# Routing of a two-layer expert network: the shared product behind the last count, counting by a scan and three products, the shared store in the expert stage

**Trace summary.** The page is one execution under the profiler, slowest core; times in us unless marked ns, Lnnn a source line. Parts: engine busy times, 40 slices in busy tenths (PEclk is TensorE's granted clock), DMA queues, the critical chain, the costliest instruction groups (busy, mean ns, idle before and its releaser), DMA issues. The chain is left out here.

```text
span 2293.9 us, 34642 instructions
## 1 busy us (share of the span) xinstructions
PE 2076.7 (91%) x12848; PEld 1072.9 (47%) x12848; DVE 1331.1 (58%) x2170; ACT 1222.6 (53%) x1714; POOL 624.9 (27%) x305
## 2 busy tenths in 40 slices
PE   7799999999998599996669999999999889699993
PEld 5322322322323499995413333333333256599993
DVE  6588888888886322223677887887877341111114
ACT  4499889899896111111307766766767721233331
POOL 2466666666563201111310000000000024222221
PEclk9899999999999599998759999999999965799997
DMA  8512121212111756664610000000000051566663
GB/s 257 177 60 80 48 94 51 90 45 93 49 49 43 256 170 233 216 212 131 163 42 8 8 15 8 15 8 9 14 8 1 1 190 56 175 184 184 183 184 103
DMA packets 116239, 224.40 MB, mean 98 GB/s; under 512 B 15369, under 2 KB 81802, under 8 KB 110058
## 3 DMA queue, kind: packets, MB, share of 16 engines
q1 hardware_dynamic: 100058, 203.13, 26.5%
q0 software_dynamic: 11232, 14.47, 3.6%
q10 hardware_dynamic: 4784, 4.59, 0.6%
HBM read 153.30 MB, written 68.34 MB: 97 GB/s over the span
## 5 line engine op out<-in xcount | busy, mean ns | idle before, releaser
L975 DVE TENSOR_SCALAR arena<-psum 128x1024 f32<-128x1024 f32 x416 | 493.0, 1220 | 118.4 <-PE psum L939 118.4
L1270 ACT ACTIVATE arena<-psum 128x512 f32<-128x512 f32 x832 | 435.2, 602 | 232.1 <-PE psum L1178 231.6
L1205 DVE TENSOR_REDUCE arena<-psum 128x1 f32<-128x802 f32 (+1 forms) x512 | 481.8, 986 | 126.3 <-PE psum L1148 124.7
L842 POOL TENSOR_TENSOR arena<-arena 128x2048 f32<-128x2048 f32 x112 | 402.6, 3600 | 229.3 <-DVE arena L975 229.3
L891 PE MATMUL psum<-arena 128*32 128x512 f32 x3328 | 400.8, 598 | 2.7 <-ACT arena L1006 2.5
L1006 ACT ACTIVATE arena<-arena 128x2048 f32<-128x2048 f32 x208 | 383.7, 1896 | 1.0 <-POOL arena L842 1.0
L1716 PE MATMUL psum<-arena 128*128 128x128 f32 x2720 | 318.1, 277 | 4.3 <-DVE arena L1796 3.5
L1716 PEld LDWEIGHTS psum<-arena 128*128 128x128 f32 x2720 | 317.1, 194 | 8.8 <-issue 4.6
L1148 PE MATMUL psum<-arena 99*128 99x512 bf16 (+2 forms) x1024 | 275.2, 352 | 30.6 <-DVE arena L1205 16.0
L1178 PE MATMUL psum<-arena 102*128 102x512 bf16 x832 | 268.6, 387 | 5.0 <-ACT arena L1270 3.1
L939 PE MATMUL psum<-arena 96*128 96x512 bf16 x832 | 225.2, 385 | 11.0 <-DMA arena<-q_parts 9.9
(11 more groups left out here) (183 smaller groups left out, 1365.2 us busy)
## 6 DMA issues: line engine op xcount, KB each, us to landing
arena<-in_w SPq DMA_DIRECT2D x55, 1024.0 KB, 5.0
arena<-in_w SPq DMA_DIRECT2D x23, 2048.0 KB, 7.7
sorted_in<-xnT SPq DMA_DIRECT2D x64, 512.0 KB, 5.1
arena<-q_parts SPq DMA_DIRECT2D x192, 64.0 KB, 2.2
arena<-k_parts SPq DMA_DIRECT2D x24, 416.0 KB, 8.0
arena<-sorted_in SPq DMA_DIRECT2D x62, 129.0 KB, 2.1
q_parts<-arena SPq DMA_DIRECT2D x24, 256.0 KB, 2.2
k_parts<-arena SPq DMA_DIRECT2D x12, 416.0 KB, 5.6
```

The costliest lines, as they stand in the source:

```text
L842: pool.tensor_tensor(unit(ering, place(c, v, NE)), p, p, ALU.mult).then_inc(squared_pool, 1)
L975: dve.tensor_scalar(unit(pring, place(c, v, NN))[:, 2 * QC * (i % 2):2 * QC * (i % 2 + 1)], pair(i), 1.0, 1.0, ALU.add, ALU.max).then_inc( ...
L1205: dve.tensor_reduce(mx2[:, m // 2, m % 2:m % 2 + 1], slot[k][:, 0:hi - lo], AX.X, ALU.max).then_inc(mread, 1)
L1270: act.activation(ring[:, i % NW, :], b.bank[i % NS1][:, :], ACT.Exp).then_inc(exped, 1)
```

**Timings so far.**

| what | us |
|---|---|
| median of 3 runs (lowest to highest) | 2295.71 (2295.21 to 2298.41) |
| the profiled execution: its time, its span | 2295.66, 2293.9 |
| first routing: its first instruction; end of its last scatter's issue; first instruction of the experts | 734.31; 789.61; 793.90 |
| second routing: its first instruction; first transpose of the experts | 1851.61; 1968.91 |
| end of the last scatter-add's issue; first load of `acc` in the combine | 2260.75; 2266.66 |
| busy over the span: TensorE, VectorE, ScalarE, GpSimd | 2076.7, 1331.1, 1222.6, 624.9 |

**Task.**

```python
def _L0_ffn_ref(hidden_states, router_w, router_b, w1, w2):       # 8 experts, each token to one
    logits = x @ router_w + router_b
    route = jax.nn.softmax(logits, axis=1)
    max_prob = jnp.max(route, axis=1, keepdims=True)
    max_ind = jnp.argmax(route, axis=1)
    for e in range(num_experts):
        h = x @ w1[e]
        a, g = jnp.split(h, 2, axis=1)
        y = jax.nn.silu(a) * g @ w2[e]
        out = jnp.where((max_ind == e)[:, None], y, out)
    out = out * max_prob
...
def _L1_ffn_ref(x, W1, b1, W2, b2, gate_W, shared_W, shared_b, gamma, beta):   # each token to two
    probs = jax.nn.softmax(flat @ gate_W, axis=-1)
    topk_w, topk_idx = jax.lax.top_k(probs, TOP_K)
    topk_w = topk_w / topk_w.sum(axis=-1, keepdims=True)
    combine = (jax.nn.one_hot(topk_idx, n_exp, dtype=flat.dtype) * topk_w[..., None]).sum(axis=1)
    out = 0.5 * jax.nn.gelu(flat @ shared_W + shared_b, approximate=False)
    for e in range(n_exp):
        h = jax.nn.gelu(flat @ W1[e] + b1[e], approximate=False)
        out = out + combine[:, e:e + 1] * (h @ W2[e] + b2[e])
    mean = out.mean(axis=-1, keepdims=True)
    ...
x = x + _L0_xattn_ref(_layernorm(x), ...)
x = x + _L0_ffn_ref(_layernorm(x), ...)
x = x + _L1_xattn_ref(_layernorm(x), ...)
x = x + _L1_ffn_ref(_layernorm(x), ...)
```

**Modification.** The shared product leaves the chunk loop and runs for all four chunks behind the last count, so all four turned chunks are kept; its bias is added by VectorE on the way out of PSUM, and there are four banks for it. Counting takes a running sum over the token tiles (a scan on VectorE, with the tile index innermost), a carry of earlier chunks, and three products instead of one for each tile and each earlier chunk. The Gelu, the halving and the store of the shared rows move into the expert stage, where GpSimd issues the store in four parts ahead of its scatter-adds. The loads of `acc` for the combine are issued at the end of the expert stage.

```diff
-PE_ROUTE = (("T", 0), ("S", 0), ("T", 1), ("S", 1), ("N", 0), ("Sh", 0), ("T", 2), ("N", 1), ("S", 2), ("Sh", 1),
-            ("T", 3), ("N", 2), ("S", 3), ("Sh", 2), ("N", 3), ("Sh", 3))
-
-
-ACT_ROUTE = (("N", 0), ("T", 0), ("N", 1), ("T", 1), ("E", 0), ("N", 2), ("T", 2), ("E", 1), ("Sh", 0), ("N", 3),
-             ("T", 3), ("E", 2), ("Sh", 1), ("E", 3), ("Sh", 2), ("Sh", 3))
+PE_ROUTE = (("T", 0), ("S", 0), ("T", 1), ("S", 1), ("N", 0), ("T", 2), ("N", 1), ("S", 2), ("T", 3), ("N", 2),
+            ("S", 3), ("N", 3))
+
+
+ACT_ROUTE = (("N", 0), ("T", 0), ("N", 1), ("T", 1), ("E", 0), ("N", 2), ("T", 2), ("E", 1), ("N", 3), ("T", 3),
+             ("E", 2), ("E", 3))
...
+    if l == 1:
+        b.shared = b.carve([P, NT, D])
+    b.expert_at = b.used
     xall = b.carve([P, top * NT, ROW])
-    xnT = [b.xnT, b.carve([P, DC, QC])]
-    shared = b.carve([P, NT, D])
+    xnT = [b.xnT] + [b.carve([P, DC, QC]) for _ in range(3 if l else 1)]
...
-    shared_b = b.carve([1, D])
+    shared_b = b.carve([P, 2, D])
...
-    onehot = b.carve([P, NCH, A, E])
-    part = b.carve([P, NCH, E])
-    hits = b.carve([P, A, E])
+    onehot = b.carve([P, NCH, E, A])
+    upto = b.carve([P, E, A])
+    open_sum = b.carve([P, E, A])
+    carry = b.carve([P, NCH, E])
+    above = b.carve([P, P])
+    hits = b.carve([P, E, A])
...
     def ranks(c):
         return b.bank[6 + c % 2][:, 64:64 + A * E]
+
+    def share_bank(c, half):
+        return b.bank[(4, 0)[c % 2] + half]
 
     with nc.Block() as block:
         @block.sync
...
             sp.dma_start(iota_t, io["iota"][0:1, 0:T].to_broadcast([P, T])).then_inc(loaded, 16)
             if l == 0:
                 sp.dma_start(gate_b, io["gate_bias"].rearrange("(a n) -> a n", a=1)).then_inc(loaded, 16)
-                sp.dma_start(b.acc[0][0:S, :].rearrange("(t p) d -> p t d", p=P), b.x[:, :, :]).then_inc(initial, 16)
+                sp.dma_start(b.acc[0][0:S, :].rearrange("(t p) d -> p t d", p=P), b.x[:, :, :]).then_inc(b.initial, 16)
             else:
                 sp.dma_start(shared_w, io["shared_w"].rearrange("(c p) n -> p c n", p=P)).then_inc(loaded, 16)
-                sp.dma_start(shared_b, io["shared_b"].rearrange("(a n) -> a n", a=1)).then_inc(loaded, 16)
+                for half in range(2):
+                    sp.dma_start(shared_b[:, half], io["shared_b"].rearrange("(a n) -> a n", a=1).to_broadcast([P, D])
+                                 ).then_inc(loaded, 16)
             load_resident(sp, b, io, l)
             sp.wait_ge(named, 2)
             for t in range(2):
                 load_up(sp, b, io, l, t)
-            if l == 1:
-                sp.wait_ge(halved, 1)
-                sp.dma_start(b.acc[1][0:S, :].rearrange("(t p) d -> p t d", p=P), shared).then_inc(initial, 16)
-            sp.wait_ge(initial, 16)
+            if l == 0:
+                sp.wait_ge(b.initial, 16)
             sp.wait_ge(loaded, LOADS)
 
...
             def copy_turned(c):
                 for kk in range(DC):
                     act.wait_ge(turned, DC * c + kk + 1)
-                    if c >= 2:
-                        act.wait_ge(logit, c - 1)
-                        if l == 1:
-                            act.wait_ge(shares, 2 * (c - 1))
-                    act.activation(xnT[c % 2][:, kk, :], b.bank[kk][:, :], ACT.Copy).then_inc(copied, 1)
-
-            def shared_copy(c):
-
-                for half in range(2):
-                    act.wait_ge(shares, 2 * c + half + 1)
-                    act.activation(shared[:, c * TC + 2 * half:c * TC + 2 * half + 2, :],
-                                   b.bank[4 + half].rearrange("p (j d) -> p j d", j=2), ACT.Copy
-                                   ).then_inc(shared_out, 1)
+                    if c >= NT_RING:
+                        act.wait_ge(logit, c - NT_RING + 1)
+                    act.activation(xnT[c % NT_RING][:, kk, :], b.bank[kk][:, :], ACT.Copy).then_inc(copied, 1)
 
...
-            run = {"N": lambda c: norm_scalar(act, b, c, s), "T": copy_turned, "E": gate_exp, "Sh": shared_copy}
+            run = {"N": lambda c: norm_scalar(act, b, c, s), "T": copy_turned, "E": gate_exp}
             for step, c in ACT_ROUTE:
-                if l == 1 or step != "Sh":
-                    run[step](c)
-            if l == 1:
-                act.wait_ge(shared_out, 2 * NCH)
-                act.activation(shared[:, :, :], shared[:, :, :], ACT.Gelu).then_inc(active, 1)
+                run[step](c)
 
...
             def share(c):
 
                 for half in range(2):
-                    if c >= 1:
-                        pe.wait_ge(shared_out, 2 * (c - 1) + half + 1)
+                    bank = share_bank(c, half)
+                    if c >= 2:
+                        pe.wait_ge(shared_out, 2 * (c - 2) + half + 1)
+                    elif c == 1:
+                        pe.wait_ge(copied, DC * NCH)
                     for j in range(2 * half, 2 * half + 2):
-                        out = b.bank[4 + half][:, (j % 2) * D:(j % 2 + 1) * D]
+                        out = bank[:, (j % 2) * D:(j % 2 + 1) * D]
                         for kk in range(DC):
-                            pe.matmul(out, xnT[c % 2][:, kk, j * P:(j + 1) * P], shared_w[:, kk, :], start=(kk == 0),
-                                      stop=False)
-                        mm = pe.matmul(out, b.ones[0:1, :], shared_b, start=False, stop=True)
+                            mm = pe.matmul(out, xnT[c][:, kk, j * P:(j + 1) * P], shared_w[:, kk, :],
+                                           start=(kk == 0), stop=(kk == DC - 1))
                     mm.then_inc(shares, 1)
 
             def number(c):
 
+                if c == 0:
+                    pe.wait_ge(prepared, 3)
                 pe.wait_ge(onehots, c + 1)
                 if c >= 2:
                     pe.wait_ge(numbered, c - 1)
-                out = ranks(c).rearrange("p (a e) -> p a e", e=E)
-                pe.matmul(out, b.tri[:, :], onehot[:, c], start=True, stop=False)
-                for a in range(A - 1):
-                    mm = pe.matmul(out[:, a + 1:A, :], b.ones[:, :],
-                                   onehot[:, c, a:a + 1, :].to_broadcast([P, A - 1 - a, E]), start=False,
-                                   stop=(c == 0 and a == A - 2))
-                for o in range(c):
-                    if o == c - 1:
-                        pe.wait_ge(parted, c)
-                    mm = pe.matmul(out, b.ones[:, :], part[:, o:o + 1, :].to_broadcast([P, A, E]), start=False,
-                                   stop=(o == c - 1))
-                mm.then_inc(ranked, 1)
-
-            run = {"T": turn, "S": score, "N": number, "Sh": share}
+                out = ranks(c)
+                pe.matmul(out, above, onehot[:, c].rearrange("p e a -> p (e a)"), start=True, stop=False)
+                if c >= 1:
+                    pe.wait_ge(carried, c)
+                    pe.matmul(out.rearrange("p (e a) -> p e a", a=A), b.ones[:, :],
+                              carry[:, c - 1].rearrange("p (e a) -> p e a", a=1).to_broadcast([P, E, A]),
+                              start=False, stop=False)
+                pe.wait_ge(summed, c + 1)
+                pe.matmul(out, b.ones[:, :], upto.rearrange("p e a -> p (e a)"), start=False, stop=True
+                          ).then_inc(ranked, 1)
+
+            run = {"T": turn, "S": score, "N": number}
             for step, c in PE_ROUTE:
-                if l == 1 or step != "Sh":
-                    run[step](c)
-            pe.wait_ge(parted, NCH)
+                run[step](c)
+            pe.wait_ge(carried, NCH)
             pe.wait_ge(numbered, NCH)
-            for c in range(NCH):
-                mm = pe.matmul(SPARE, b.ones[:, :], part[:, c, :], start=(c == 0), stop=(c == NCH - 1))
-            mm.then_inc(totals, 1)
+            pe.matmul(SPARE, b.ones[:, :], carry[:, NCH - 1, :], start=True, stop=True).then_inc(totals, 1)
+            if l == 1:
+                for c in range(NCH):
+                    share(c)
 
...
+
+            pool.memset(open_sum[:, :, 1:A], 1.0).then_inc(prepared, 1)
+            pool.memset(open_sum[:, :, 0:1], 0.0).then_inc(prepared, 1)
+            pool.tensor_tensor(above, b.tri[:, :], b.ones[:, :], ALU.subtract).then_inc(prepared, 1)
 
             def copy(c):
 
...
                                       ALU.subtract).then_inc(shifted, 1)
                 link(dve.tensor_copy(at_f[:, c], best_at[:, of_chunk(c), 0:top].rearrange("p t r -> p r t")))
                 dve.tensor_tensor(onehot[:, c],
-                                  at_f[:, c].rearrange("p r (t a) -> p (r t) a", a=1).to_broadcast([P, A, E]),
-                                  iota_e.rearrange("p (a e) -> p a e", a=1).to_broadcast([P, A, E]),
+                                  at_f[:, c].rearrange("p r (a t) -> p a (r t)", a=1).to_broadcast([P, E, A]),
```

(76 more changed lines are left out.)

**Outcome.** New time over old: 0.9764, so faster.

The changed kernel takes 2241.44 us (median of 4 runs, 2239.93 to 2245.31) against 2295.81 us before, 54.4 us less: ratio 0.9764, 95% interval 0.9747 to 0.9781. The profiled execution took 2242.65 us.

A forecast was written before the change was run, and what follows sets the result against it. The prediction took TensorE's program order to bound the second routing, with GpSimd's scatters setting its end after the change. Sum: 2295.7 - 47 - 4 - 2 + 3 = about 2246 us, range 2239 to 2258.

The forecast's parts named there:

- the largest term: Second routing: 47 us gained by moving the four shared blocks behind the last count, experts transposing first near 1922.
- the pace of the scatters on GpSimd: Second routing after the change: a scatter every 1.27 us, 32 and two row copies ending near 1914, set the end.
- TensorE's program order sets the time: Second routing: each chunk's shared product, about 13 us a block, stands between one count and the next at 1.2 GHz.
- the removed work: Second routing: bias products and most counting products dropped from TensorE, 3.10 us a chunk.
- The clock: Moved shared product: clock rises within the first 6 us, so 17 to 20 us; if it stays low, gain some 12 us smaller.
- The counting: First routing: fewer counting passes, about 1 us a chunk, 4 us gained; second routing starts its scatters 2.5 us earlier.
- 6 instead of 14: First routing: number of counting passes after the change against before, about 1 us a chunk.
- four products: Shared product in the second routing: four products take 2.05 us, the pace used per token tile.
- The end: Last loads no longer wait for the stage boundary, 5.9 us after the last scatter-add's issue: 2 us gained.
- The store: Expert stage: the 2 MB store of shared rows competes with the experts' weight loads, 2 to 4 us lost.

**Why the prediction was right, and where it was wrong.**

The time came out as predicted (2246 forecast, range 2239 to 2258, 2241.4 measured), and most terms of the sum were near in size. The cause that it named for the largest term was wrong. The size of that term held because it was worked out from the pace of the scatters on GpSimd, which sets the end once TensorE is fast enough. That TensorE became fast enough came from another part of the change, to which the forecast gave no price; in this the forecast was lucky.

- **"TensorE's program order sets the time": the step that failed.** The forecast took 47 us, in the second routing, from moving the four blocks of the shared product behind the last count. The stage did shrink by 46.6 us (117.30 to 70.74, from its first instruction to the experts' first transpose), but not by the move: with the blocks put back between the counts and the rest of the change kept, the kernel took 2242.5 us and the stage 71.4 us. With the blocks moved (and the store in the experts), but counting and bias product as before, the kernel took 2287.8 us, and only 4.2 us of the 46.6 were left: the blocks then ended 15 us later after the stage's start than in the kernel before (109.1 us against 94.0), and what followed them in the stage took 19 us less (4.0 against 23.3), because Gelu, halving and store had left it.
- **The main cause is the bias product of one row that the change takes out of TensorE.** Taken out of the kernel before, with VectorE adding the bias and nothing else changed, it gave 41 us of the 54 (ratio 0.9821, stage 117.30 to 80.55 us). Put back into the changed kernel it cost 29.9 us of the stage (2270.8 us in all); with the same bias as a product of 128 rows the kernel took 2240.9 us, as without any. It cost by its own time, and above all by the clock: as long as these products stood in the blocks, a token tile took 3.15 us at a granted clock of 0.50; with products of 128 rows in their place the clock rose to full and a tile took 1.30 us; without any it rose too and a tile took about 0.88 us (48 matmul rows in 10.52 us, four a tile). The forecast named the bias product among the removed work and gave it no price of its own.
- **The clock.** The forecast of 17 to 20 us for the moved product with a rising clock came close (16 us). The rise was expected because the clock had risen in the experts' dense products. It is owed to the missing bias product: in one piece behind the last count, with the one-row product, the blocks ran 50 us at 0.50.
- **Why the order costs nothing once the clock rises.** With the blocks between the counts they take 3.7 to 5.4 us, and they bring a higher clock to the turns (transposes of a chunk) and scores around them (a turn 1.10 us instead of 1.97). Then 32 scatters at 1.27 us on GpSimd set the end in either order. That limit the forecast named rightly: the experts' first transpose was forecast 70 us after the stage's start and came after 70.7. It holds with the new counting: with the old one and the blocks behind the last count, the blocks ended 7.0 us behind the last scatter, and TensorE set the end.
- **The counting** was sized at 4 us for the first routing and 2.5 us ahead of the first scatter of the second. It measured 5.3 us and 7.75 us (old counting put back: 2253.0 us), because in the second it also delays the totals and the start of the shared product (57.7 us after the stage's start instead of 46.0). The forecast's "6 instead of 14" passes hold for the fourth chunk of the first routing only: the trace shows 8, 10, 12 and 14 before, and 4, 6, 6 and 6 after. Its "four products" in 2.05 us are four matmul rows, which are two fp32 products; neither reading changes the sum. Against the kernel before, the first scatter of the second routing came only 1.5 us earlier (20.9 us after the stage's start instead of 22.4): the first score now waits 1.64 us, where it waited 0.69, and the wait ends with the load of the bias, which now goes to all 128 partitions.
- **The end**: 2 us forecast for the earlier loads, 3.7 measured. They are issued at 2212.28, and the last stage, which starts at 2216.3, finds its rows there. From the last scatter-add's issue to the end it takes 29.4 to 29.9 us in all six kernels with the earlier loads, and 33.1 and 33.2 us in the two without.
- **The store**: beside the weight loads it was to cost 2 to 4 us; the expert stage took 0.9 us longer, less than the 3 to 4 us by which stretches without a change differ, so no cost is shown. What its move out of the routing stage gives there was not tried alone, and the forecast had no term for it. With only the bias product taken out of the kernel before, the first transpose came 14.1 us after the last scatter's end, behind Gelu, halving and store; in the changed kernel it comes 7.4 us after it. An estimate from these two is 6.7 us of the stage.
- The Trainium skill ("TensorE: Matmul & The Clock Gate", What's actually happening) says that the low clock is the default and that the engine's activity releases it. The trace agrees for blocks of full-array products (0.50, then 1.00 from 1898 to 1908.6), and differs if activity is taken to be the profile's busy time: in the kernel before, the window below is busy throughout, at 0.50.

```profile
1872.00:1946.00 74.00, 74.00 (x209) 50.31 (x209) 17.61 (x107) 7.72 (x19) 32.95 (x34) 0.50 0.34 115
```

Not settled: whether the one-row products hold the clock down because they use one row of the array, or by the pause around them. With them the rows of the weight loads show 0.65 us of idle time, put down to "issue", both ahead of and behind each one-row product; the bias spread over 128 rows removed that too. At the same low clock its first tile took 2.70 us (1891.25 to 1893.95) against 3.15, so an estimate of the pause is 0.45 us a tile. The profile counts TensorE as busy across it, since the ends of matmuls are modelled. Nor are one-row products needed for a low clock: in the changed kernel it is 0.50 in the last scores and counts of the stage, with TensorE busy for 8.11 of 10 us.

**What to carry to other kernels.**

Look at the granted clock beside TensorE's busy time: TensorE at 0.50 took 2.08 us for the four matmul rows of a token tile that took 1.03 us at 1.00, and it was shown busy throughout in both cases; what stands between the large products may be the reason. A bias by a product with a row of ones is not small change (41 us here); add it where the result leaves PSUM, or spread it over all 128 rows: both took the same time here. Before an order is credited with a gain, undo the order alone. Where a change moves several things, look for two that work against each other: with the blocks moved at the low clock they ended 15 us later, and the 19 us that Gelu, halving and store gave by leaving the stage hid that.

**What the runs showed that I had not expected.**

- A product of one row costs as much as one of 128: 710 ns for a matmul row of 1 x 256 against 674 ns for one of 128 x 256, both at 0.50. The Trainium skill ("TensorE: Matmul & The Clock Gate", LDWEIGHTS (loading the stationary operand)) says of the weight load that its columns count and not its rows; the trace agrees, with 308 ns for 1 x 128 and 324 ns for 128 x 128 at 0.50. The lines are the groups, from 1890 to 1940, of the changed kernel with the one-row product put back:

```profile
L1479 PE MATMUL psum<-arena 128*128 128x256 f32 x48 | 24.9, 674 | 0.0
...
L1481 PE MATMUL psum<-arena,ones 1*128 1x256 f32 x32 | 19.5, 710 | 0.0
...
L1479 PEld LDWEIGHTS psum<-arena 128*128 128x128 f32 x48 | 14.1, 324 | 10.0 <-issue 7.8
...
L1481 PEld LDWEIGHTS psum<-arena,ones 1*128 1x128 f32 x32 | 8.0, 308 | 10.4 <-issue 10.4
```
- TensorE was shown busy for 74 of 74 us at half clock before, in blocks of 13 us; how long the clock stays low is not told by busy time.
- In the first routing the experts' weight loads are now issued at 787.22, ahead of the last scatter (787.70), where before they came behind it. The time from the last scatter's issue to the next stage grew from 4.3 to 7.9 us (788.66 to 796.60). It is 7.7 to 8.2 us in all four kernels with the new counting, where the loads go first, and 4.1 to 4.3 us in all four with the old. That the scatter waited behind those loads is read from the order only; no run changed the order alone. It cost nothing: from the last scatter's issue to the experts' first transpose it took 13.3 us before and 12.5 us after, since the sorted rows landed 3.4 us after their load was issued instead of 7.8.
